# A selective scan and a cosine transform of one kernel: work moved between engines, and one turn kept on chip

**Profile.** One profiled execution on the slowest core, in us unless ns is written; L12 is line 12 of the kernel. 1 busy time (PEld: TensorE's weight loads), 2 busy tenths in 40 slices (PEclk: granted clock), 3 DMA queues, 4 the chain that ended last, 5 costly groups with the idle time before them and its releaser, 6 DMA issues. The chain is left out here.

```text
span 4861.2 us, 75650 instructions
## 1 busy us (share of the span) xinstructions
PE 4086.2 (84%) x28448; PEld 3588.4 (74%) x28448; DVE 3639.4 (75%) x3292; ACT 2819.7 (58%) x4362; POOL 3051.4 (63%) x1453
## 2 busy tenths in 40 slices
PE   8878988988888988988988888857999986099994
PEld 4367777778777777777787777746888875099994
DVE  5669999999999999999999999932333334167773
ACT  5566576567567567567566567443444443067672
POOL 0069999999999999999999999900000000544445
PEclk9989999999999999999999999977999996599996
DMA  2466676666766666676666666642100013356563
GB/s 113 173 202 225 226 235 223 218 231 222 231 232 221 219 226 222 224 236 223 218 229 229 226 225 219 200 173 88 65 9 5 9 27 88 115 199 222 207 220 111
DMA packets 298967, 873.70 MB, mean 180 GB/s; under 512 B 29866, under 2 KB 116786, under 8 KB 289698
## 3 DMA queue, kind: packets, MB, share of 16 engines
q1 hardware_dynamic: 280994, 764.53, 47.2%
q0 software_dynamic: 17664, 105.02, 5.8%
HBM read 779.25 MB, written 90.18 MB: 179 GB/s over the span
## 5 line engine op out<-in xcount | busy, mean ns | idle before, releaser
L918 POOL TENSOR_TENSOR sc_hc<-sc_hst,sc_crow 128x1024 f32<-128x1024 f32 x640 | 1507.3, 2363 | 198.8 <-DVE sc_hst L966 174.9
L966 DVE TENSOR_TENSOR_SCAN sc_hst<-sc_da,sc_ring 128x1024 f32<-128x1024 f32 x640 | 1441.7, 2274 | 148.4 <-ACT sc_ring L838 108.2
L698 PE MATMUL sc_ring<-sc_table,sc_ut 128*128 128x128 f32 x10240 | 1282.7, 280 | 77.9 <-DVE sc_hst L966 40.7
L728 PE MATMUL sc_yps<-keep_identity,sc_hc 128*128 128x128 f32 x8192 | 1037.3, 275 | 315.2 <-POOL sc_hc L918 315.1
L698 PEld LDWEIGHTS sc_ring<-sc_table,sc_ut 128*128 128x128 f32 x10240 | 1223.6, 196 | 100.2 <-issue 51.8
L728 PEld LDWEIGHTS sc_yps<-keep_identity,sc_hc 128*128 128x128 f32 x8192 | 915.0, 141 | 397.2 <-POOL sc_hc L918 363.9
L911 POOL TENSOR_TENSOR sc_dbx<-sc_dtx,sc_brow 128x1024 f32<-128x1024 f32 x384 | 910.4, 2371 | 261.0 <-DVE sc_dtx L947 261.0
L838 ACT ACTIVATE sc_da<-sc_dt,sc_nega 128x1024 f32<-128x1024 f32 x640 | 728.3, 1143 | 300.2 <-DVE sc_hst L966 294.7
L966 DVE TENSOR_TENSOR_SCAN sc_ring<-sc_ring,sc_dbx 128x1024 f32<-128x1024 f32 x384 | 872.7, 2273 | 4.3 <-ACT sc_ring L838 3.6
L838 ACT ACTIVATE sc_ring<-sc_dt,sc_nega 128x1024 f32<-128x1024 f32 x384 | 427.9, 1114 | 612.7 <-DVE sc_hst L966 332.4
L974 DVE TENSOR_TENSOR sc_hc<-sc_ring,sc_crow 128x1024 f32<-128x1024 f32 x384 | 470.3, 1225 | 17.8 <-DVE sc_ring L966 3.6
(11 more groups left out here) (216 smaller groups left out, 4998.0 us busy)
## 6 DMA issues: line engine op xcount, KB each, us to landing
sc_crow<-scratch_rows SPq DMA_DIRECT2D x1024, 512.0 KB, 4.8
sc_brow<-scratch_rows SPq DMA_DIRECT2D x96, 512.0 KB, 6.0
sc_src<-scratch_xc SPq DMA_DIRECT2D x64, 512.0 KB, 5.8
scratch_sorted<-so_zero SPq DMA_DIRECT2D x40, 256.0 KB, 4.7
mo_xr<-scratch_sorted SPq DMA_DIRECT2D x40, 256.0 KB, 2.8
scratch_y<-mo_yo SPq DMA_DIRECT2D x40, 256.0 KB
scratch_sz<-fr_sz SPq DMA_DIRECT2D x4, 2048.0 KB, 6.5
scratch_xc<-fr_xco SPq DMA_DIRECT2D x4, 2048.0 KB, 7.5
```

The lines of the kernel that those rows point to most:

```text
L698: mm = pe.matmul(out[:, t * P:(t + 1) * P], ut[:, g % 2, t, :], table[:, r, t, :], start=True, stop=True)
L728: mm = pe.matmul(yps[:, t, :], hc[:, U % HCS, t * P:(t + 1) * P], ident[:], start=False, stop=(n == NST - 1), is_transpose=True, skip_grou ...
L918: pool.tensor_tensor(hc[:, U % HCS, :], hst[:, grank(U) % HS, :], crow[:, U % CRING, :], ALU.mult).then_inc(s_hg, 1)
L966: dve.tensor_tensor_scan(ordered(out), ordered(decay), ordered(inputs), 0.0, ALU.mult, ALU.add).then_inc(s_h, 1)
```

**Old kernel.**

| | us |
|---|---|
| time, median of 3 runs | 4868.9 (4852.56 to 4873.3) |
| the profiled execution, its time | 4862.98 |
| the profiled execution, its span | 4861.2 |
| TensorE matmul busy | 4086.2 (84%) |
| VectorE busy | 3639.4 (75%) |
| GpSimd busy | 3051.4 (63%) |
| ScalarE busy | 2819.7 (58%) |

**Reference program.**

```python
def step(h, inp):
    x_l, dt_l, B_l, C_l = inp
    da = jnp.exp(dt_l[..., None] * A)
    h = da * h + (dt_l * x_l)[..., None] * B_l[:, :, None, :]
    y = jnp.einsum('bkdn,bkn->bkd', h, C_l)
    return (h, y)
```

```python
y = jnp.einsum('bchw,vw->bchv', x, Wx)
out = jnp.einsum('bchv,kh->bckv', y, Wy)
...
logits = flat @ router_w.T
probs = jax.nn.softmax(logits, axis=-1)
topk_probs, topk_idx = jax.lax.top_k(probs, TOP_K)
```

**Patch.** In the scan, `VN` has five states, evenly spaced, so VectorE makes five products with C a group and GpSimd eleven. Of the eleven states in `GN`, ten are still fed from the table; state 12 is fed by ScalarE, which scales the turned dt*x by B (eight operations a group), and by TensorE, which turns that back. GpSimd's dt and dt*x stand at two places (states 5 and 8). The skip term or the earlier sum is added at state 8 or 11 of the group. In the transform stage the product along w comes out by channels, VectorE's copy reorders it, TensorE transposes it back and ScalarE copies it; the scratch in memory is gone. The logits of an image are a step of their own, and the first half's exponentials come before the last image's routing.

```diff
@@ -425,20 +425,25 @@
     TB = L // P
-    VN = (2, 5, 7, 10, 13, 15)
+    VN = (2, 5, 8, 11, 14)
     GN = tuple(n for n in range(NST) if n not in VN)
-    NV, NGN = len(VN), len(GN)
+    SN = (12,)
+    TN = tuple(n for n in GN if n not in SN)
+    NV, NGN, NS, NT = len(VN), len(GN), len(SN), len(TN)
+    AHEAD = 10
     CRING, SRC, DAS, DBXS, HS, HCS, TILES3 = 4, 6, 2, 2, 3, 4, 3
...
     PAIR = 2 * DB
-    DT_AT, DELTA_AT, TURN_AT, XP_AT, BT_AT, TAB_AT, TAB_SPAN = 1, 6, 10, (3, 6), 12, 3, 25
+    DT_AT, DELTA_AT, PRODUCT_AT, TURN_AT, XP_AT, BT_AT, TAB_AT, TAB_SPAN = 1, 5, 8, 10, (3, 6), 12, 3, 25
+    SUM_AT, SUM_AT_XP = 8, 11
     with ExitStack() as ctx:
@@ -618,9 +625,9 @@
                 kq = g // DB
-                if n == 0 and g >= 1 and g + SRC - 1 < NG:
+                if n == 4 and g >= 1 and g + SRC - 1 < NG:
                     sp.wait_ge(s_dtx, g)
-                    sp.wait_ge(s_ns, NST * (g - 1) + 1)
+                    sp.wait_ge(s_ns, NST * (g - 1) + SUM_AT_XP + 1)
                     if g >= 3 and (g + SRC - 1) % DB == 0:
@@ -689,44 +696,45 @@
                 g, n = unit(U)
-                r = GN.index(n)
-                pe.wait_ge(s_ut, g + 1)
-                pe.wait_ge(s_tab, g // DB * NGN + r + 1)
-                wait_tile(pe, "x", U)
                 out = tile("x", U)
-                for t in range(TB):
-                    mm = pe.matmul(out[:, t * P:(t + 1) * P], ut[:, g % 2, t, :], table[:, r, t, :],
-                                   start=True, stop=True)
+                if n in SN:
+                    s = SN.index(n)
+                    pe.wait_ge(s_su, NS * g + s + 1)
+                    wait_tile(pe, "x", U)
+                    for t in range(TB):
+                        mm = pe.transpose(out[:, t * P:(t + 1) * P], su[:, s, t, :], ident[:])
+                else:
+                    r = TN.index(n)
+                    pe.wait_ge(s_ut, g + 1)
+                    pe.wait_ge(s_tab, g // DB * NT + r + 1)
+                    wait_tile(pe, "x", U)
+                    for t in range(TB):
+                        mm = pe.matmul(out[:, t * P:(t + 1) * P], ut[:, g % 2, t, :], table[:, r, t, :],
+                                       start=True, stop=True)
                 mm.then_inc(s_fl, 1)
...
                     pe.matmul(yps[:, t, :], src[:, g % SRC, t * P:(t + 1) * P], skip[:, c, :],
-                              start=(t % 4 == 0), stop=False, skip_group_check=True)
+                              start=False, stop=False, skip_group_check=True)
...
                     tokens = slice(h * TB // 2, (h + 1) * TB // 2)
-                    pe.matmul(yps[:, tokens, :], ident[:], sums(g % DB)[:, tokens], start=True, stop=False,
+                    pe.matmul(yps[:, tokens, :], ident[:], sums(g % DB)[:, tokens], start=False, stop=False,
                               skip_group_check=True)
...
                 g, n = unit(U)
-                _, k, _ = info(g)
-                if n == 0:
-                    if g > 0:
-                        drained(pe, g - 1)
-                    if k == 0:
-                        skip_term(g)
-                    else:
-                        earlier_sum(g)
+                if n == 0 and g > 0:
+                    drained(pe, g - 1)
                 wait_hc(pe, U)
...
                     mm = pe.matmul(yps[:, t, :], hc[:, U % HCS, t * P:(t + 1) * P], ident[:],
-                                   start=False, stop=(n == NST - 1),
+                                   start=(n == 0 and t % 4 == 0), stop=(n == NST - 1),
                                    is_transpose=True, skip_group_check=True)
@@ -747,6 +755,11 @@
                     nsum(U - 1)
+                if 0 <= U < NU and n == (SUM_AT_XP if g % PAIR == PAIR - 2 else SUM_AT):
+                    if info(g)[1] == 0:
+                        skip_term(g)
+                    else:
+                        earlier_sum(g)
                 if U >= 0 and g + 1 < NG:
@@ -837,6 +850,18 @@
+            def scaled(g, s, t):
+                n = SN[s]
+                if t == 0:
+                    act.wait_ge(s_ut, g + 1)
+                    act.wait_ge(s_bt, g // DB + 1)
+                    if g > 0:
+                        act.wait_ge(s_fl, grank((g - 1) * NST + n) + 1)
+                op = act.activation(su[:, s, t, :], ut[:, g % 2, t, :], ACT.Identity,
+                                    scale=bt[:, g // DB % 2, t, n:n + 1])
+                if t == TB - 1:
+                    op.then_inc(s_su, 1)
+
@@ -880,24 +905,29 @@
                             bt_copy(g // DB + 1)
+                for s in range(NS):
+                    if 0 <= n - SN[s] + AHEAD < TB:
+                        scaled(g, s, n - SN[s] + AHEAD)
...
                     if kq < NK and step < TAB_SPAN:
-                        for o in range(step * NGN * TB // TAB_SPAN, (step + 1) * NGN * TB // TAB_SPAN):
+                        for o in range(step * NT * TB // TAB_SPAN, (step + 1) * NT * TB // TAB_SPAN):
                             table_op(kq, o)
...
         def _(pool):
-            def deltas(g):
+            def delta(g):
                 pool.wait_ge(s_ln, g + 1)
                 pool.wait_ge(s_rl, g + 1)
-                d, x = dt[:, g % 2, :], dtx[:, g % 2, :]
-                pool.tensor_tensor(d, d, x, ALU.add).then_inc(s_dt, 1)
+                d = dt[:, g % 2, :]
+                pool.tensor_tensor(d, d, dtx[:, g % 2, :], ALU.add).then_inc(s_dt, 1)
+
+            def delta_product(g):
                 pool.wait_ge(s_dt, g + 1)
                 pool.wait_ge(s_src[g % SRC], 16 * (g // SRC + 1))
-                pool.tensor_tensor(x, d, src[:, g % SRC, :], ALU.mult).then_inc(s_dtx, 1)
+                pool.tensor_tensor(dtx[:, g % 2, :], dt[:, g % 2, :], src[:, g % SRC, :], ALU.mult).then_inc(s_dtx, 1)
@@ -924,8 +954,11 @@
                 g, n = unit(U)
-                if U >= 0 and g + 1 < NG and n == DELTA_AT:
-                    deltas(g + 1)
+                if U >= 0 and g + 1 < NG:
+                    if n == DELTA_AT:
+                        delta(g + 1)
+                    if n == PRODUCT_AT:
+                        delta_product(g + 1)
@@ -1605,8 +1640,8 @@
     GB = 2 * TB
-    STEPS = (("w", 0), ("w", 1), ("w", 2), ("h", 0), ("w", 3), ("h", 1), ("r", 0), ("h", 2), ("r", 1), ("h", 3),
-             ("r", 2), ("r", 3))
+    STEPS = (("w", 0), ("w", 1), ("t", 0), ("w", 2), ("t", 1), ("h", 0), ("w", 3), ("t", 2), ("h", 1), ("t", 3),
+             ("r", 0), ("h", 2), ("r", 1), ("l", 0), ("h", 3), ("r", 2), ("l", 1), ("r", 3), ("l", 2), ("l", 3))
     TILES3 = 3
@@ -1685,16 +1720,8 @@
-            x_in(0)
-            x_in(1)
             for i in range(B):
-                sp.wait_ge(s_g, 2 * i + 2)
-                sp.dma_start(g_d[i].rearrange("(t p) c -> p t c", p=P), g[:, i % 2]).then_inc(s_gst, 16)
-                sp.wait_ge(s_gst, 16 * i + 16)
-                for w in range(4):
-                    sp.dma_start(gw[w * W:(w + 1) * W, i], turned(g_d[i], w)).then_inc(s_gw[i], 16)
-                if i + 2 < B:
-                    x_in(i + 2)
+                x_in(i)
@@ -1703,15 +1730,27 @@
                     for t in range(HB):
-                        mm = pe.matmul(rows("w", i, h)[:, t, :], dctw[:], v[:, i % 2, h * HB + t, :], start=True, stop=True)
+                        for c in range(CB):
+                            mm = pe.matmul(tile("w", i, h)[:, (c * HB + t) * P:(c * HB + t + 1) * P],
+                                           v[:, i % 2, h * HB + t, c * P:(c + 1) * P], dctw[:], start=True, stop=True)
                     mm.then_inc(s_wp, 1)
+            def turn_back(i):
+                pe.wait_ge(s_gt0, 2 * i + 2)
+                for h in range(2):
+                    wait_tile(pe, "t", i, h)
+                    for t in range(HB):
+                        for c in range(CB):
+                            mm = pe.transpose(rows("t", i, h)[:, t, c * P:(c + 1) * P],
+                                              gt[:, i % 2, c, (h * HB + t) * P:(h * HB + t + 1) * P], ident[:])
+                    mm.then_inc(s_gp, 1)
+
             def along_h(i):
-                pe.wait_ge(s_gw[i], 64)
                 for h in range(2):
+                    pe.wait_ge(s_gw, 2 * i + h + 1)
                     wait_tile(pe, "h", i, h)
                     for t in range(HB):
-                        mm = pe.matmul(rows("h", i, h)[:, t, :], dcth[:], gw[:, i, h * HB + t, :], start=True, stop=True)
+                        mm = pe.matmul(rows("h", i, h)[:, t, :], dcth[:], gw[:, i % 2, h * HB + t, :], start=True, stop=True)
                     mm.then_inc(s_hp, 1)
@@ -1723,6 +1762,8 @@
+
+            def logits_of(i):
                 for h in range(2):
@@ -1735,10 +1776,14 @@
                     along_w(i)
+                elif k == "t":
+                    turn_back(i)
                 elif k == "h":
                     along_h(i)
+                elif k == "r":
```

(73 more changed lines are left out.)

**Estimate beforehand.** No engine alone was taken to pace the scan; VectorE, GpSimd and TensorE wait for one another, GpSimd's 42.5 us a group being a floor. 4868.9 - 128 (scan) - 45 (transform) = 4696, said as 4700 us, 8 times in 10 between 4645 and 4765.

**After the run.** The edit saved 1.6% of the run time.

The changed kernel took 4781.7 us (median of 4 runs, 4778.6 to 4783.5) against 4869.0 us before: ratio 0.9836, 95% interval 0.9811 to 0.9862, 87 us faster.

What follows compares the result with a forecast made beforehand.

Steps and rivals of the forecast that it cites:

- the waits were to shrink: Scan stage: even spacing, deltas in two places and the moved sum shrink waits, 2.3 us VectorE and 3.5 us GpSimd a group.
- 46 and 44.0 us forecast: Scan group length: about 46 us before, 44.0 us after, 64 x 2.0 = 128 us less.
- The floor: Scan group: GpSimd keeps 18 operations (11, 5 and 2), so 42.5 us stays the least length.
- the way in which the kernel would end slower: Scan: TensorE and ScalarE feed the ring too late, each group grows to 47.5 us, 4920 us; chance of slower 0.02.
- 45 us forecast: Transform stage: turning on chip and moving the first half's gates save 45 us, all on the path.
- the 36 expected: Transform stage: most of two 15.8 us waits and one 8.3 us wait goes by turning on chip.
- the two waits of 15.8 us: Transform stage: VectorE idle 15.8 us before each late residual, put down to the way through memory.
- the 8.3 us wait: Transform stage: TensorE idle 8.3 us before a product, put down to the way through memory.
- the 9 expected: End of transform stage: about 9 us of the 17.7 us softmax wait, as first half's gates move under the last image's routing.
- the forecast of 173 us by its sum: Whole kernel: 128 us from the scan and 45 us from the transform stage, 4868.9 to 4696 us.

**Why the prediction was wrong.**

The forecast was 4700 us, between 4645 and 4765; the measured time was 4781.7 us. The direction held, the gain was half of what was forecast (87 us of 169).

**What caused the measured gain.** 53 us come from the scan stage and 25 us from the transform stage. By VectorE's account of the stage the 53 us are the product with C taken off it: its busy time fell by 61 us, and its idle time did not fall, it was 166 us before and 174 us after. GpSimd's work stayed at 2680 us, and its idle time fell from 209 to 154 us. That VectorE's lighter work came back as time hung on the two placements: with the five states alone, the kept sum at the group's start and GpSimd's deltas together, VectorE was busy for as little as in the changed kernel but idle for 385 us, and the kernel took 4992.3 us, 3040 us of it in the scan stage against 2889 before. With the placements alone on the six old states the scan stage took 2926 us; with both, 2836 us. So neither gains by itself. On the five states the placement of the sum is worth 126 us and that of the deltas 83 us, and the two add up. By the traces both work through TensorE, which makes the inputs for eleven states in the same order in which it adds up results: what stands ahead of an input, 2 us of kept sum or a wait of 4.1 us for GpSimd, makes VectorE's scan late.

The Trainium skill, "TensorE: Matmul & The Clock Gate", section "Step-by-step: what each phase is for", says that only weight loads are pulled ahead and that the matmuls themselves stay in program order. The trace of the kernel with both placements undone agrees: the eight transposes of a sum waited 4.10 us for GpSimd's product, and the next input's matmuls, whose data did not depend on that product, ran only after them.

**The step that failed in the scan: the waits were to shrink.** The prediction took 1.2 us a group off VectorE's work and 0.8 us off its waits (2.3 us before, 1.5 us after), as the even spacing, the deltas in two places and the moved sum were to shrink them. The busy time fell by 61 / 64 = 0.95 us a group, but the idle time rose by 8 / 64 = 0.1 us: ahead of the scans that TensorE feeds VectorE waited for 99.4 us in place of 148.4, but ahead of those that GpSimd feeds for 48.3 us in place of 4.3. GpSimd's waits, forecast to fall from 3.5 to 1.5 us a group, fell from 3.3 to 2.4. The group became 45.1 - 44.3 = 0.8 us shorter, not 2.0. In sum the placements left VectorE's idle time where it had been and kept it from doubling.

**The same miss by the lengths of a group: 46 and 44.0 us forecast, 45.1 and 44.3 measured.** The prediction took a group before as 46 us, by dividing the sum of VectorE's durations (43.7 us) and of GpSimd's (42.5 us) by their busy shares. The durations of VectorE's successive operations overlap (in the kernels with the deltas together or the sum at the start three scans in a row are shown as 6.63 us, where 3 x 2.276 is 6.83), and the busy share counts the overlap once. The stage's ends give (3165.5 - 276.8) / 64 = 45.1 us, and so does the count in the busy times of 1000 us before the change: 488 operations of VectorE at 22 a group are 22.2 groups, 45.1 us each. That is 64 x 0.9 = 58 us of gain that was never there, and the group after is 64 x 0.3 = 19 us more. The floor was right as a bound: GpSimd's 18 operations stayed at 42.6 to 42.7 us and its busy share rose from 93 to 95%. That neither engine alone holds the rest is shown too: with GpSimd 3.0 us a group lighter the group became 0.65 us shorter, with VectorE 2.7 us lighter 0.63 us, with TensorE relieved of 28 operations 0.05 us.

**What would have ended slower.** The five states alone lengthened the group to 47.5 us. This is the length that the prediction gave for the way in which the kernel would end slower, with TensorE's inputs too late; that mechanism is real, and the two placements are what kept the change out of it. That the length agrees to the tenth is luck, as no row gave it. Whether the states gain by being evenly spaced, by being one fewer or by the one that ScalarE feeds is open: no run tells these apart.

**The transform stage: 45 us forecast, 25 measured.** Up to the last residual it fell from 99.4 to 77.2 us, 22 us for the 36 expected: each late residual still waited, 7.50 and 5.56 us in place of 15.8, for the product along h, which itself waited for a ring tile that ScalarE had to free, and VectorE's reordering copy takes 1.95 us where the plain one took 1.22, 8 x 0.73 = 6 us of VectorE's time in all.

Here the prediction also had the cause of the waits wrong. It put the two waits of 15.8 us down to the way through memory. The rows before show TensorE's order instead: the logits of an earlier image, with a wait of 8.61 us for ScalarE's copy, stood ahead of the product along h.

```profile
4059.23 7.00 PE L1730 MATMUL dc_lgp<-dc_rw,dc_tnb 128*128 128x8 f32 x32 [8.61 <-ACT dc_tnb L1768]
...
4066.08 6.21 PE L1714 MATMUL dc_ring<-dc_gw,dc_dcth 128*128 128x256 f32 x16
...
4082.65 6.99 PE L1730 MATMUL dc_lgp<-dc_rw,dc_tnb 128*128 128x8 f32 x32 [8.61 <-ACT dc_tnb L1768]
...
4089.50 6.45 PE L1714 MATMUL dc_ring<-dc_gw,dc_dcth 128*128 128x256 f32 x16
```

Neither product waited for its load: the first one's were issued by 4052.9 us, the second's by 4063.4, and every such load landed within 5.8 us, before the first logits began and some 20 us ahead of the second product. Only the 8.3 us wait was one for memory. The change also moved the logits behind the next image's product; no run takes that apart from the turn on chip, so how the 22 us divide is open.

The end, from the last residual to the gates, fell from 40.0 to 36.9 us, 3 us for the 9 expected. The first half's gates did move under the routing of the last image, but that end hardly waited for them. Before, the last logits ended at 4123.4 us and the second half's softmax began at 4127.9, behind the first half's gates, so 4.4 us were to be had, not 9. After, two sets of logits stand in a row, 6.83 and 6.99 us, at a granted clock of 0.50 (the 1.2 GHz level), where the same 32 matmuls took 3.64 us earlier in this stage. ScalarE waited 7.84 us between them, since both use one buffer.

On the copy: the Trainium skill, "SBUF — State Buffer", section "Door 1: The DMA port swizzle", says that each access which crosses to a new 16-byte line pays a penalty. The copy writes each next element 128 bytes on, and the trace agrees in direction, with 1.95 against 1.22 us; no run here takes the stride away alone.

Taken together: 58 + 19 us in the scan and 20 us in the transform stage of gain that did not come make 97 us; the forecast of 173 us by its sum less 97 is 76, with 79.6 us between the two spans and 87 between the medians.

**What to carry to other kernels.**

Where an engine works in order and both feeds a chain and collects from it, ask of each operation what input stands behind it: the sum moved by some states was worth 126 us, and 28 operations a group less on that engine (3.6 us) nothing. A better balance of work can lose by itself (4992 us) and win only with the order that goes with it (4782 us), so try the parts apart and together. Take the length of a loop's step from the ends of its stage or from a count of its operations, not from summed durations over a busy share. And before a wait is put down to a transfer, look at what the engine that is waited for did meanwhile: here it ran logits.

**What the runs showed of the hardware.**

A wait on TensorE could cost more than its own length. In the kernel with both placements undone TensorE ran for 8.4 of 8.6 us at a granted clock of 1.00, stood for 4.10 us, and then took 3.47 us in place of 1.95 for 16 records of matmuls, at a granted clock of 0.53, close to the lower level of 1.2 GHz: 1.5 us on top of the wait.

```profile
2005.00:2013.60 8.60, 8.37 (x74) 7.97 (x72) 8.57 (x6) 8.60 (x21) 7.66 (x4) 1.00 0.56 185
...
2018.60:2022.10 3.50, 3.50 (x19) 3.50 (x18) 0.65 (x1) 3.50 (x9) 3.50 (x2) 0.53 0.77 239
```

From 1000 to 2900 us the granted clock was 0.95 in that kernel and 0.99 in the changed one. In the transform stage the same logits took 3.64 us or 6.83 to 6.99 us; in the 18 us around the slow ones the granted clock was 0.50:

```profile
4030.00:4048.00 18.00, 15.56 (x72) 15.40 (x72) 8.18 (x14) 3.88 (x5) 0.00 (x0) 0.50 0.00 0
```

TensorE was busy for 15.6 of these 18 us and was still granted the lower level; in the 20 us from 4010 us on it had been busy for 13.0 us, at 0.80.
